# A graph-attention kernel: the node stage in two loops, with the first gathers under the second

### What is the reference?

```python
xn = layernorm(x)
h = einsum('nf,hfd->hnd', xn, W)              # 8 heads
a_s, a_d = (h * att_src).sum(-1), (h * att_dst).sum(-1)
e = leaky_relu(a_s[:, src] + a_d[:, dst], 0.2)   # per edge, softmax over the edges of a dst
agg = sum over heads of gw[h] * segment_sum(h[src] * alpha)
gat = layernorm(agg + bias + xn) @ Wo.T + bo
q, k, v = rmsnorm(xn) @ w_qkv                 # linear attention: elu(q) + 1, elu(k) + 1
kv = einsum('nhd,nhm->hdm', k, v)
mix = residual and norm of (q @ kv, normalised) @ w_out
x = x + gat + mix
x = x + top-2 mixture of 16 experts on layernorm(x)
```

### What was edited?

The node stage has two loops. The first normalises all tiles in place, turns them into the place that later holds the turned queries, forms the scores from V alone, and stores the rows. The second multiplies the kept turned tiles by query, key and value, and forms kv and the turned queries. The scaling of the query, key and value weights moves behind the first loop's copies on ScalarE. After the stores, GpSimd gathers gad and the first 48 chunks in the node stage, SyncE makes ad_step and adsd there, and the stores of the flags come after them. The ring, gad and adsd are allocated in the outer scope; W, its transposes and one scratch tile lie in the ring's memory. The edge stage's GpSimd starts with chunk 48.

```diff
+FIRST_ROWS = 48
+        rows = sb("rows", [P, RING, RW], ctx=edge_ctx)
+        flat_rows = rows[:, :, :].rearrange("p r f -> p (r f)")
...
-            W = sb("W", [P, KD, H, D], ctx=ctx)
+            W = flat_rows[:, 0:WN].rearrange("p (k h d) -> p k h d", k=KD, h=H)
...
+            xT = lambda t: qT[:, :, t * P:(t + 1) * P] if isinstance(t, int) else qT[:, :, ds(t * P, P)]
...
+                    moves.wait(sp)
+                    sp.wait_ge(s_gad, 16 * SJ)
+                    sp.dma_start(ad_step.rearrange("(j p) n -> p j n", p=P), gad[:, :, :]).then_inc(moves.sem, 16)
+                    moves.expect(1)
+                    moves.wait(sp)
+                    sp.dma_start(adsd[:, :, :], ad_step.rearrange("(g s) (d h) -> (s d) g h", s=HG, h=H)).then_inc(moves.sem, 16)
...
+                    pool.wait_ge(moves.sem, 16 * (NT + 1))
+                    for j in range(SJ):
+                        pool.indirect_dma_start(gad[:, j, :], None, ad_rows.rearrange("(w d) h -> w (d h)", d=DW), at_row(rowc[:, 1, j:j + 1])).then_inc(s_gad, 16)
+                    for k in range(FIRST_ROWS):
+                        if k >= FLY:
+                            pool.wait_ge(s_rows[k % FLY], 16 * (k // FLY))
+                            pool.sem_inc(fetched, 1)
+                        pool.indirect_dma_start(rows[:, k, :], None, node_rows[:, :], at_row(srcT[:, k:k + 1])).then_inc(s_rows[k % FLY], 16)
...
-                    pipeline(act, NT, [(3, qTs), (0, copies), (1, exps), (1, vs)])
+                    pipeline(act, NT, [(2, qTs), (0, exps), (0, vs)])
...
+                    def scores(t, c, r):
+                        wait(pe, xT_sb, t)
+                        wait(pe, a_sb, t - 2)
+                        for k in range(KD):
+                            mm = pe.matmul(pV[c][:, 0:2 * H], xT(t)[:, k, :], V[:, k, :], start=(k == 0), stop=(k == KD - 1))
+                        mm.then_inc(a_ps.sem, 1)
+                    for tau in range(NT + 1):
+                        for lag, stage in ((0, xTs), (1, scores)):
+                            if 0 <= tau - lag < NT:
+                                stage(tau - lag, (tau - lag) % 2, (tau - lag) // 2)
+                    wait(pe, a_sb, NT - 1)
+                    pe.wait_ge(a_wq, H + KD)
...
-                            mm = pe.matmul(pV[c][:, 0:D + 2 * H], xT[:, c, k, :], wq[:, k, 2 * D:3 * D + 2 * H], start=(k == 0), stop=(k == KD - 1))
+                            mm = pe.matmul(pV[c][:, 0:D], xT(t)[:, k, :], wq[:, k, 2 * D:3 * D], start=(k == 0), stop=(k == KD - 1))
...
-                    pipeline(pe, NT, [(3, kv), (0, xTs), (1, qkv)])
+                    for tau in range(NT + 2):
+                        for lag, stage in ((2, kv), (0, qkv)):
+                            if 0 <= tau - lag < NT:
+                                stage(tau - lag, (tau - lag) % 2, (tau - lag) // 2)
...
-                    for k in range(CHUNKS):
-                        if k >= FLY and k % FLY == 0:
+                    for k in range(FIRST_ROWS, CHUNKS):
+                        if k % FLY == 0:
```

More of the change, by code:

```diff
@@ L238, in build @@
         rowc = sb("rowc", [P, 2, SJ], U32, edge_ctx)
+        gad = sb("gad", [P, SJ, P], ctx=edge_ctx)
+        adsd = sb("adsd", [P, SP_ // HG, H], ctx=edge_ctx)
+        rows = sb("rows", [P, RING, RW], ctx=edge_ctx)
+        flat_rows = rows[:, :, :].rearrange("p r f -> p (r f)")
+        ad_step = dram("ad_step", (SP_, P))
+        s_gad = sem("s_gad")
+        s_rows = [sem(f"s_rows{c}") for c in range(FLY)]
+        fetched = sem("fetched")
         with ExitStack() as ctx:
@@ L242, in build @@
             ends = sb("ends", [1, 3, C1], ctx=ctx)
-            junk = sb("junk", [P, C1], ctx=ctx)
+            WN = KD * H * D
+            junk = flat_rows[:, 2 * WN:2 * WN + C1]
             may_go = sb("may_go", [1, CHUNKS], ctx=ctx)
@@ L258, in build @@
             s_gsd, tabs, tabs_ps = sem("s_gsd"), sem("tabs"), sem("tabs_ps")
-            W = sb("W", [P, KD, H, D], ctx=ctx)
+            W = flat_rows[:, 0:WN].rearrange("p (k h d) -> p k h d", k=KD, h=H)
             attT = sb("attT", [P, KD, H, 2], ctx=ctx)
-            WT = sb("WT", [P, KD, H, KD, P], ctx=ctx)
+            WT = flat_rows[:, WN:2 * WN].rearrange("p (k h d n) -> p k h d n", k=KD, h=H, d=KD)
             wq = sb("wq", [P, KD, 3 * D + 2 * H], ctx=ctx)
@@ L270, in build @@
             rr = sb("rr", [P, NT], ctx=ctx)
-            xs = sb("xs", [P, 2, D], ctx=ctx)
-            xT = sb("xT", [P, 2, KD, P], ctx=ctx)
+            xT = lambda t: qT[:, :, t * P:(t + 1) * P] if isinstance(t, int) else qT[:, :, ds(t * P, P)]
             ez = sb("ez", [P, 2, 2 * D], ctx=ctx)
@@ L291, in build @@
             a_gw, a_rs = sem("a_gw"), sem("a_rs")
-            normed, copied, xT_ps, xT_sb = (Count(sem(n)) for n in ("normed", "copied", "xT_ps", "xT_sb"))
+            normed, a_ps, xT_ps, xT_sb = (Count(sem(n)) for n in ("normed", "a_ps", "xT_ps", "xT_sb"))
             qkv_ps, elu_e, v_sb = Count(sem("qkv_ps")), Count(sem("elu_e")), Count(sem("v_sb"), 2)
@@ L314, in store @@
                         sp.sem_inc(s_gate, 1)
-                        wait(sp, copied, t)
-                        sp.sem_inc(s_gate, 1)
                         sp.dma_start(row(node_rows, t), tile(xna, t, 0, RW)).then_inc(moves.sem, 16)
[L319 to L325, removed]
-                    sp.dma_start(ad_rows.rearrange("(t p) h -> p t h", p=P), ad[:, :, :]).then_inc(moves.sem, 16)
-                    moves.expect(NT + 1 + SJ)
+                    pipeline(sp, NT, [(0, store)])
+                    sp.dma_start(ad_rows.rearrange("(t p) h -> p t h", p=P), ad[:, :, :]).then_inc(moves.sem, 16)
+                    moves.expect(NT + 1)
+                    moves.wait(sp)
[4 more added lines that the diff above has]
+                    sp.dma_start(adsd[:, :, :], ad_step.rearrange("(g s) (d h) -> (s d) g h", s=HG, h=H)).then_inc(moves.sem, 16)
+                    moves.expect(1)
+                    moves.wait(sp)
+                    sp.wait_ge(flagged, 1)
+                    for j in range(SJ):
+                        sp.dma_start(flag_rows[j * P * H:(j + 1) * P * H, :].rearrange("(p h) e -> p h e", h=H),
+                                     flags[:, j, :].unsqueeze(1).to_broadcast([P, H, P + 1])).then_inc(moves.sem, 16)
+                    moves.expect(SJ)
                     moves.wait(sp)
@@ L358, in _ @@
                             act.activation(WT[:, k, h:h + 2, :, :], pw4[j // 2 % 4][:, :].rearrange("p (h d n) -> p h d n", h=2, d=KD), ACT.Copy).then_inc(a_wq, 1)
-                    act.wait_ge(s_wq, 48)
-                    for k in range(KD):
-                        act.activation(wq[:, k, 0:3 * D], wq[:, k, 0:3 * D], ACT.Copy, scale=wn1[:, k:k + 1]).then_inc(a_wq, 1)
                     act.wait_ge(v_stat, NT + 1)
@@ L365, in _, with copy_x @@
                     act.activation(rr[:, :], rr[:, :], ACT.Sqrt, bias=eps[:, 1:2]).then_inc(a_rs, 1)
[L367 to L371, removed]
+                    def copy_x(t, c, r):
                         wait(act, xT_ps, t)
-                        wait(act, qkv_ps, t - 2)
-                        act.activation(xT[:, c, :, :], pT[c][:, 0:D].rearrange("p (k f) -> p k f", k=KD), ACT.Copy).then_inc(xT_sb.sem, 1)
+                        act.activation(xT(t), pT[c][:, 0:D].rearrange("p (k f) -> p k f", k=KD), ACT.Copy).then_inc(xT_sb.sem, 1)
+                    pipeline(act, NT, [(0, copy_x)])
+                    act.wait_ge(s_wq, 48)
+                    for k in range(KD):
+                        act.activation(wq[:, k, 0:3 * D], wq[:, k, 0:3 * D], ACT.Copy, scale=wn1[:, k:k + 1]).then_inc(a_wq, 1)
                     def exps(t, c, r):
@@ L394, in qTs @@
                         wait(act, qT_ps, t)
-                        act.activation(qT[:, :, t * P:(t + 1) * P] if isinstance(t, int) else qT[:, :, ds(t * P, P)],
-                                       pq[:, 0:D].rearrange("p (k f) -> p k f", k=KD), ACT.Copy).then_inc(qT_sb.sem, 1)
-                    pipeline(act, NT, [(3, qTs), (0, copies), (1, exps), (1, vs)])
+                        act.activation(xT(t), pq[:, 0:D].rearrange("p (k f) -> p k f", k=KD), ACT.Copy).then_inc(qT_sb.sem, 1)
+                    pipeline(act, NT, [(2, qTs), (0, exps), (0, vs)])
                 @block.tensor
@@ L426, in _ @@
                     pe.wait_ge(v_W, 1)
-                    pe.wait_ge(a_wq, H + KD)
                     def xTs(t, c, r):
@@ L432, in xTs @@
                         for k in range(KD):
-                            mm = pe.transpose(pT[c][:, k * P:(k + 1) * P], xs[:, c, k * P:(k + 1) * P], ident)
+                            mm = pe.transpose(pT[c][:, k * P:(k + 1) * P], tile(xna, t, k * P, (k + 1) * P), ident)
                         mm.then_inc(xT_ps.sem, 1)
+                    def scores(t, c, r):
+                        wait(pe, xT_sb, t)
+                        wait(pe, a_sb, t - 2)
```

(52 more changed lines are left out.)

### What does the profiler show before the change?

The page is one execution under the profiler, slowest core; times in us unless marked ns, Lnnn a source line. Parts: engine busy times, 40 slices in busy tenths (PEclk is TensorE's granted clock), DMA queues, the critical chain, the costliest instruction groups (busy, mean ns, idle before and its releaser), DMA issues. The chain is left out here.

```text
span 1457.0 us, 30589 instructions
## 1 busy us (share of the span) xinstructions
PE 1155.7 (79%) x6194; PEld 939.7 (64%) x6195; DVE 1008.6 (69%) x2988; ACT 513.2 (35%) x2126; POOL 762.8 (52%) x822
## 2 busy tenths in 40 slices
PE   4996598998989988866771399999996489999940
PEld 4664366666666665544550388888885479999940
DVE  6665388888888888855683269899985345555539
ACT  2553233333323323212202256565552223333320
POOL 1001776776766667766501246676665235555543
PEclk9998599999999999988895699999997699999985
DMA  6152678888888888867667833333325872222244
GB/s 201 42 100 83 131 232 257 259 257 255 249 250 249 248 260 244 257 183 214 205 161 233 208 126 114 119 119 120 124 94 182 287 243 73 73 67 71 73 151 148
DMA packets 223189, 253.67 MB, mean 174 GB/s; under 512 B 60148, under 2 KB 198497, under 8 KB 219361
## 3 DMA queue, kind: packets, MB, share of 16 engines
q1 hardware_dynamic: 184513, 145.14, 32.4%
q0 software_dynamic: 28416, 96.97, 22.2%
q10 hardware_dynamic: 10144, 10.30, 2.6%
HBM read 138.63 MB, written 115.84 MB: 175 GB/s over the span
## 5 line engine op out<-in xcount | busy, mean ns | idle before, releaser
L742 POOL DMA_INDIRECT rows<-node_rows,srcT x391 | 402.8, 1030 | 172.6 <-issue 78.7
L1055 PE MATMUL pO<-rows,pw 128*128 x1184 | 331.5, 407 | 42.5 <-DVE acc L838 33.3
L838 DVE SCALAR_TENSOR_TENSOR acc<-acc,rsc,pO 128x257 f32<-128x257 f32 x592 | 281.6, 476 | 54.2 <-PE pO L1055 33.3
L1055 PEld LDWEIGHTS pO<-rows,pw 128*128 128x128 f32 x1184 | 211.9, 197 | 95.5 <-issue 70.7
L1560 PE MATMUL pW_<-W_again,aT 128*128 128x256 f32 x800 | 183.4, 383 | 19.7 <-DVE res L1660 19.7
L1560 PEld LDWEIGHTS pW_<-W_again,aT 128*128 128x128 f32 x800 | 150.2, 193 | 38.8 <-DVE res L1660 20.0
L1621 PEld LDWEIGHTS pa<-xeT,w1e 128*128 128x128 f32 x1024 | 126.7, 195 | 5.7 <-issue 2.0
L1529 ACT ACTIVATE hT<-pa,b 128x128 f32<-128x128 f32 x256 | 73.2, 369 | 158.8 <-PE pa L1621 147.8
L1621 PE MATMUL pa<-xeT,w1e 128*128 128x128 f32 x1024 | 127.3, 278 | 1.2 <-DVE xeT L1806 1.2
L1428 POOL DMA_INDIRECT g_rows<-yw,xe x64 | 65.6, 1025 | 117.9 <-DVE yw L1840 112.9
L924 ACT ACTIVATE asb<-rows 128x8 f32 x592 | 72.8, 209 | 124.3 <-POOLq L731 107.9
(11 more groups left out here) (333 smaller groups left out, 2105.9 us busy)
## 6 DMA issues: line engine op xcount, KB each, us to landing
agg_rows<-acc SPq DMA_DIRECT2D x296, 256.0 KB
w<-in_ffn_w SPq DMA_DIRECT2D x32, 512.0 KB, 5.6
xe<-xs_rows ACTq DMA_DIRECT2D x64, 130.5 KB, 2.1
rows<-node_rows,srcT POOLq DMA_INDIRECT x391
w<-g_rows SPq DMA_DIRECT2D x24, 256.0 KB, 6.2
node_rows<-xna SPq DMA_DIRECT2D x25, 136.0 KB, 1.7
xna<-in_x SPq DMA_DIRECT2D x5, 640.0 KB, 11.2
mix_rows<-hx SPq DMA_DIRECT2D x25, 128.0 KB
```

Of the source, the lines that this page charges most:

```text
L742: pool.indirect_dma_start(rows[:, k % RING, :], None, node_rows[:, :], at_row(srcT[:, k:k + 1])).then_inc(s_rows[k % len(s_rows)], 16)
L838: dve.scalar_tensor_tensor(out=acc[:, k % VA, s % HG, 0:D + 1], in0=before, scalar=rsc[:, g % V2, s:s + 1], in1=pO[n % PB][:, 0:D + 1], op ...
L1055: pe.matmul(pO[n % PB][:, 0:D + 1], pw[:, s // HG, s % HG, :], rows[:, ds(at[s % 4], 1), 0:D + 1].rearrange("p c f -> p (c f)"), start=Tru ...
```

### How fast was the old version?

| what | value |
|---|---|
| median of 3 runs | 1459.09 us (1454.24 to 1460.84) |
| the profiled execution's own time | 1458.82 us |
| its span | 1457.0 us |
| TensorE matmul, busy | 1155.7 us (79%) |
| VectorE, busy | 1008.6 us (69%) |
| GpSimd, busy | 762.8 us (52%) |
| ScalarE, busy | 513.2 us (35%) |

### Faster or slower?

New time over old: 1.0106, so slower.

With the change the kernel takes 1474.83 us (median of 4 runs, 1474.43 to 1476.33), beside 1459.96 us before: a ratio of 1.0106, interval 1.0072 to 1.0140. It is slower by 15 us, where 7 us had been forecast.

What follows compares the result with a forecast made beforehand. TensorE in the gapless node stage and the edge stage's start, awaiting GpSimd's fetches, were taken to set the time. Terms +16 - 8 - 1 = +7 us gave 1466 us, 8 in 10 between 1459 and 1475.

Steps and rivals of the forecast that it cites:

- +16 for the node stage: Node stage on TensorE: 21 us first loop plus 1.5 us passage minus 6.8 us saved, so it ends 16 us later.
- -8 for the start of the edge stage: First edge group: without ScalarE's wait for rows and VectorE's for adsd, scores start near 155.2, not 163.17; 8 us won.
- -1 for the first groups: Edge stage, first groups: 1 us allowed as gain from the early chunks, beyond the earlier start.
- the price of a tile in the first loop: Node stage, first loop: 0.22 us transposes plus four passes, about 0.76; with ScalarE's copy 0.8 to 0.9 per tile.
- the passage to the second loop: Node stage, between the loops: 1.5 us until scaled weights and last scores let the second loop begin.
- The narrow price of 0.134 us: First loop's four narrow passes per tile: 0.134 us each, taken from 8.58 us for 64 such passes before.
- The second loop at 3.25 us per tile: Node stage, second loop: 3.25 us per tile, down from 3.52, without transposes and 16 columns; 25 tiles save 6.8 us.
- The edge stage starts 8 us sooner after its block begins: Edge stage, first group: prepared rows and adsd remove two waits, worth 8 us; constant loads and bias parts stay ahead.
- A lead of 48 chunks is worth little beyond this: Edge-stage ring: little gain past the start, since it holds 55 and GpSimd already waited 95.4 us for free slots.

### Why was the prediction right in sign and half in size?

The forecast was +7 us: +16 for the node stage, -8 for the start of the edge stage, -1 for the first groups. The traces show +29.6 at the start of the edge stage, which is +30.2 at its first mask on VectorE, then -8.9 over the first two of its 37 groups, so a lag of 21.3 us from group 2 on. Some 6 us of it came back at the end of the edge stage and behind it, which no term of the forecast held and no run explains; without that luck the forecast would have missed by more.

**What made the kernel slower is the added pass over the tiles: 33.8 us (40.82 to 74.62) for turns and narrow score products, with TensorE busy for 31.5 of 33 us at a granted clock of 0.50.** With only 12 chunks gathered early, and with all gathers put back into the edge stage, this pass took 33.8 us again, at 0.50. The second loop, relieved of the turns and the 16 columns, saved 7.1 us (85.4 from its first product to the last kv product, beside 92.5 for the single loop from its first turn), where 6.8 had been forecast, and the early gather 8 to 9 us.

The trace of the kernel before held a sign of this. Its attention product is 64 narrow passes without a gap, and while TensorE ran them the granted clock fell from 1.00 to 0.50 (stretches of its trace: start and end, length, busy time of PE, weight loads, DVE, ACT, POOL, granted clock, DMA share, GB/s; the product ends at 37.2 us):

```profile
32.00:34.00 2.00, 2.00 (x20) 2.00 (x19) 1.38 (x7) 0.85 (x2) 0.00 (x0) 1.00 0.09 8
34.00:36.00 2.00, 2.00 (x12) 2.00 (x12) 1.09 (x6) 1.43 (x2) 0.00 (x0) 0.55 0.00 0
36.00:38.00 2.00, 1.30 (x7) 1.25 (x8) 0.73 (x3) 0.68 (x4) 0.53 (x1) 0.50 0.06 2
```

- *The step that failed is the price of a tile in the first loop, two turns and four narrow passes: "about 0.76 us, and with the wait for ScalarE's copy perhaps 0.8 to 0.9: 21 us for 25 tiles".* A tile took 1.34 us: the turns 0.46 where the sum had 0.22, the passes 0.73 where it had 0.54, and 0.15 for the wait for VectorE's next tile (not ScalarE's copy). The price of the turns came from the single loop, which ran at a clock of 0.98. The new loop holds nothing but turns of 128 columns and products of 16 columns, and TensorE ran it at 1.2 GHz from end to end. With a product of 496 columns added to the first eight tiles alone the clock rose to 1.00, five narrow tiles behind them took 1.03 us each, and then the clock fell and the tiles took 1.34 us again. So about 25 x 0.31 = 8 us of the 11 us missed here (33.8 beside 21 and 1.5 for the passage to the second loop) are the clock, an estimate from these two paces in one profile; the rest is the wait for VectorE's next tile, which made 1.03 us of the 0.8 to 0.9 even at the high clock.
- *The narrow price of 0.134 us was taken from a row that was itself mixed:* it is the attention product of the kernel before, 8.58 us for 64 passes, which ran partly at 1.00 and partly at 0.50, as the stretches above show. In the kernel after, the same 64 passes took 11.40 us, since the clock stood at 0.50 from 32 us on. A row whose stretch has a clock between the two levels is an average of both, and is no price for either.
- *The second loop at 3.25 us per tile:* right, 3.24 measured.
- *The edge stage starts 8 us sooner after its block begins:* right. By VectorE's first masks the gap to the kernel before shrank from 30.2 to 21.3 us. The first scores came 16.9 us after the stage's start, beside 24.3 before. With both loops kept and all gathers put back into the edge stage, that gain was lost again: 8.0 us.
- *A lead of 48 chunks is worth little beyond that:* right. With 12 early chunks in place of 48 the kernel took 1.0082 times the time before, where the change takes 1.0106; all groups to the 30th stood within 0.6 us. From group 2 on the edge stage goes at its own pace, 15 us per group and 14.3 late, in every one of the kernels compared by group.
- *What was not foreseen and is not the change's:* the first loop began 2.9 us later than the single loop did (40.82 and 37.93), since the attention product ran longer (11.40 and 8.58 us). Seven profiles with two loops had the first turns between 37.7 and 41.2 us, with the same TensorE instructions ahead of them and the attention product at 8.8 to 9.2 us in three and 11.1 to 11.7 in four, so this differs from run to run.

Open is the end of the edge stage and what follows it: from group 30 to the last product the kernels took 151 to 161 us. ScalarE waits there for rows to land (51 us in all before, 63 with the change, 71 with the gathers put back, between 610 and 790 us), and these runs do not say what makes the difference. With the change 1.7 us come back there and 4.2 us behind the edge stage, which is why the profiled difference ends at 15.8 us and not at 21.

On the clock, the Trainium skill, page "TensorE: Matmul & The Clock Gate", Part 1 (The HAM clock gate), says that the low clock is the default, that activity lifts it, and that this gate has two levels with nothing between. The traces agree on the levels: the first loop stood at 0.50 for 33 us, the second at 1.00 from 80 to 160 us. The same page of the Trainium skill, section "HAM oscillation", lays a falling clock to gaps in which TensorE stands idle. That is not what lowered it here: in the attention product it fell with TensorE busy for 2.00 of 2.00 us, behind the eight wide tiles without a gap of over 0.5 us, and it stayed low with TensorE busy for 31.52 of 33.00 us.

### What carries over to other kernels?

When a pass is split off, price it at the clock that it will get by itself, not at the clock of the dense loop that it is taken from: short turns that took 0.22 us between wide products took 0.46 alone. Look in the trace for a stretch that already holds such work alone, and see what clock it got. Read the granted clock of a stretch beside every duration that goes into a sum. A longer lead for a ring pays once, at the start, unless the consumer is shown to starve: look at whether the producer waits for free slots, and compare the start of each group between the kernels to see where a gain ends.

### What did the runs show of the hardware?

TensorE stayed at 1.2 GHz through 33 us in which the profile calls it 96% busy, with turns and 16-column products, and in the kernel before it fell from 2.4 to 1.2 GHz within 64 narrow passes without a gap (at about 34 us). With a 256-column product added to every tile it went to 2.4 GHz inside the loop (at 54 and at about 62 us in two profiles, the loops having begun at 38 and 41), with a 496-column one sooner (at 46 and 52 to 53 us). When the wide products ended at 54.6 us it fell back at about 60, among narrow tiles and without a gap of over 0.5 us. The same two turns took 0.38 us at one level and 0.63 to 0.69 at the other. So useless work made the rest of a loop run at twice the clock, but the loop did not get shorter by it: with 256 more columns per tile it took 36.2 and 38.3 us in the two profiles, beside 33.8 without, and three further executions, not profiled, took 1491 to 1502 us.
